# Four readout tiles per state on ScalarE, with the sum over states in adding DMA transfers

**Profile.** How to read it: one execution, slowest core, us unless ns; L and a number is a source line. 1 busy time by engine, 2 the same in 40 slices (tenths; PEclk the granted TensorE clock), 3 DMA queues, 4 the chain that set the end, 5 groups by cost and what they waited for, 6 DMA issues and landing times.

```text
span 1543.5 us, 29771 instructions
## 1 busy us (share of the span) xinstructions
PE 1290.5 (84%) x10740; PEld 1116.3 (72%) x10740; DVE 1275.5 (83%) x2807; ACT 895.4 (58%) x1918; POOL 1295.3 (84%) x638
## 2 busy tenths in 40 slices
PE   2454969889897988889898988989798988989996
PEld 1334857868786877878787786868687787878884
DVE  3867997989898898989899898989899898989540
ACT  2666666575656657565665747566665757564211
POOL 2999978999989899989989898998999899987022
PEclk9956979999999999999999999999999999999997
DMA  4231303325161413416160332516151331512132
GB/s 159 96 151 42 152 29 108 100 103 148 42 207 42 145 64 139 111 50 200 42 200 27 140 91 93 156 42 207 42 152 57 144 106 65 171 42 57 43 83 69
DMA packets 75093, 159.03 MB, mean 103 GB/s; under 512 B 7425, under 2 KB 57794, under 8 KB 66498
## 3 DMA queue, kind: packets, MB, share of 16 engines
q1 hardware_dynamic: 74946, 157.12, 31.8%
HBM read 113.58 MB, written 9.44 MB: 80 GB/s over the span
## 4 chain that ended last, share of the span: by engine, by line
PE 33%; DVE 25%; issue 14%; ACT 11%; POOL 10%; DMA 6%; SPq 1%; DVEq 0%; ACTq 0%; POOLq 0%
PE mb L1112 17%; DVE h L865 11%; PE hT L1099 5%; POOL yside L479 5%; DMA late<-rw_rows 4%; DVE acc L909 3%; ACT ytmp L586 3%; PE mb L1131 3%; PE mb L1121 3%; POOL mixT L491 3%; POOL v L468 2%; DMA rw_rows<-rwT 2%; DVE y L889 1%; ACT norm L692 1%; PE mb L1228 1%
## 5 line engine op out<-in xcount | busy, mean ns | idle before, releaser
L865 DVE TENSOR_TENSOR_SCAN h<-abar,v 128x512 f32<-128x512 f32 x512 | 620.0, 1212 | 10.3 <-POOL v L468 8.7
L1112 PE MATMUL mb<-whi,xhi 128*128 128x192 f16 x2048 | 514.7, 251 | 95.2 <-ACT acc L633 36.5
L572 ACT ACTIVATE abar<-dt,negA 128x512 f32<-128x512 f32 x480 | 333.8, 696 | 390.4 <-DVE h L865 386.7
L468 POOL TENSOR_TENSOR v<-u,bb 128x1024 f32<-128x1024 f32 x224 | 528.1, 2362 | 4.7 <-DMA u<-u_next 4.4
L1112 PE MATMUL mb<-whi,xlo 128*128 128x192 f16 x2048 | 514.6, 251 | 0.0
L1112 PE MATMUL mb<-wlo,xhi 128*128 128x192 f16 x2048 | 514.4, 251 | 0.0
L479 POOL TENSOR_TENSOR yside<-yside,ytmp 128x768 f32<-128x768 f32 x224 | 413.4, 1845 | 104.6 <-ACT ytmp L586 103.1
L909 DVE SCALAR_TENSOR_TENSOR acc<-mb,rws,acc 128x192 f32<-128x192 f32 x896 | 313.4, 407 | 86.9 <-PE mb L1112 86.6
L1099 PE MATMUL hT<-ident,h 128*128 128x128 f32 x2048 | 296.3, 293 | 102.6 <-ACT ytmp L586 49.1
L1099 PEld LDWEIGHTS hT<-ident,h 128*128 128x128 f32 x2048 | 249.3, 152 | 132.7 <-DVE h L865 98.6
L1112 PEld LDWEIGHTS mb<-whi,xhi 128*128 128x128 f16 x2048 | 204.7, 100 | 107.2 <-ACT acc L633 40.2
(11 more groups left out here) (134 smaller groups left out, 1265.7 us busy)
## 6 DMA issues: line engine op xcount, KB each, us to landing
bb<-b_rows SPq DMA_DIRECT2D x64, 1024.0 KB, 8.5
late<-rw_rows SPq DMA_DIRECT2D x64, 512.0 KB, 7.6
xt<-x_dram SPq DMA_DIRECT2D x16, 512.0 KB, 5.8
dt<-dt_next SPq DMA_DIRECT2D x16, 512.0 KB, 6.8
u<-u_next SPq DMA_DIRECT2D x16, 512.0 KB, 7.5
late<-x2a SPq DMA_DIRECT2D x16, 512.0 KB, 2.9
late<-late SPq DMA_DIRECT2D x16, 512.0 KB, 3.8
out_dram<-outt SPq DMA_DIRECT2D x16, 512.0 KB, 2.9
```

The lines of the kernel that those rows point to most:

```text
L468: g.tensor_tensor(v[:, n % 4], src[:], bb[:, n, :].unsqueeze(1).broadcast_to([P, CH, L]), ALU.mult).then_inc(v_done, 1)
L572: a.activation(abar[half][:], src[:, half, :], ACT.Exp, scale=negA[:, half, n:n + 1]).then_inc(abar_done, 1)
L865: w.tensor_tensor_scan(h[:, n % 2, half, :], abar[half][:], v[:, n % 4, half, :], 0.0, ALU.mult, ALU.add).then_inc(scan_done, 1)
L1112: ins = m.matmul(dst, s[:, xs, c, t * P:(t + 1) * P], wt[:, c, e * QKV:(e + 1) * QKV], start=j == 0, stop=j == len(parts) - 1)
```

**Old kernel.**

- time of the profiled execution: 1545.29 us
- its span: 1543.5 us
- TensorE busy: 1290.5 us (84%)
- VectorE busy: 1275.5 us (83%)
- GpSimd busy: 1295.3 us (84%)
- ScalarE busy: 895.4 us (58%)
- DMA, mean rate over the span: 103 GB/s
- granted TensorE clock, mean: 0.949

**Reference program.**

```python
def step(h, inp):
    x_t, dt_t, B_t, C_t = inp
    A_bar = jnp.exp(dt_t[:, :, None] * A)
    h = A_bar * h + dt_t[:, :, None] * B_t[:, None, :] * x_t[:, :, None]
    y_t = jnp.einsum('bdn,bn->bd', h, C_t)
    return (h, y_t)
...
return y + x * D_param
...
x = x + _L0_attn_ref(_layernorm(x, axis=-1), ...)
x = x + _L0_ffn_ref(_layernorm(x, axis=-1), ...)
```

**Change tried.** ScalarE scales all four row tiles of states 0 to 14. GpSimd's first add of a batch (state 0) takes four tiles and starts from y_next; for states 1 to 14 it issues a DMA transfer from ytmp to yside that adds on arrival. Each such transfer waits until the one before has landed. VectorE reads out only the last state, with all four tiles from yside. In GpSimd's order the add of a state now stands before the product v of the same step.

```diff
-READ_ORDER = [(n, k) for n in range(NS) for k in range(2) if k == 0 or n not in OFF]
+READ_ORDER = [(NS - 1, k) for k in range(2)]
...
+def added(b, n):
+
+    return 16 * (b * (SCALES - 1) + n)
...
-        ytmp = sb("ytmp", [P, 2, T - 1, D])
-        yside = sb("yside", [P, T - 1, D])
+        ytmp = sb("ytmp", [P, 2, T, D])
+        yside = sb("yside", [P, T, D])
...
                 if n == 0:
 
                     wait(pool, read_out, i * READS)
+                    g.tensor_tensor(yside[:], y_next[:], ytmp[:, n % 2], ALU.add).then_inc(first_c, 1)
                 else:
-                    wait(pool, added_c, scaled(i, n) - 1)
-                g.tensor_tensor(yside[:], y_next[:, 1:4, :] if n == 0 else yside[:], ytmp[:, n % 2],
-                                ALU.add).then_inc(added_c, 1)
+
+                    if n == 1:
+                        wait(pool, first_c, i + 1)
+                    wait(pool, added_c, added(i, n - 1))
+                    g.dma_start(yside[:], ytmp[:, n % 2], accum_op=ALU.add).then_inc(added_c, 16)
...
+                        if n - 2 in OFF:
+                            add_c(i, n - 2)
                         if n + 2 < NS:
                             b_times_u(i, n + 2, u)
-                        if n - 2 in OFF:
-                            add_c(i, n - 2)
...
-                            if "scan" in on:
-                                wait(pool, read_out, read_by_vector(i, 0, 0))
...
-                wait(act, added_c, i * SCALES + max(n - 1, 0))
-                for t in (2, 3, 1):
-                    if t == 1:
-
-                        act.wait_ge(read_out, read_by_vector(i, n, 0))
-                    ins = a.activation(ytmp[:, n % 2, t - 1, :], hT[t // 2][:, t % 2 * D:(t % 2 + 1) * D], ACT.Copy,
+                if n == 2:
+                    wait(act, first_c, i + 1)
+                elif n > 2:
+                    wait(act, added_c, added(i, n - 2))
+                else:
+                    wait(act, added_c, added(i, 0))
+                for t in range(T):
+                    ins = a.activation(ytmp[:, n % 2, t, :], hT[t // 2][:, t % 2 * D:(t % 2 + 1) * D], ACT.Copy,
                                        scale=(c_next if n < 2 else ccur)[:, t, n:n + 1])
                 ins.then_inc(scaled_c, 1)
...
-            def readout(i, n, k):
-
+            def readout(i, k):
+
+                n = NS - 1
                 dve.wait_ge(hT_full, i * 2 * NS + 2 * n + k + 1)
...
+                    dve.wait_ge(added_c, added(i + 1, 0))
+                for t in (2 * k, 2 * k + 1):
+                    ins = w.scalar_tensor_tensor(out=x2a[:, t, :], in0=hT[k][:, (t % 2) * D:(t % 2 + 1) * D],
+                                                 scalar=ccur[:, t, n:n + 1], in1=yside[:, t, :],
                                                  op0=ALU.mult, op1=ALU.add)
                 ins.then_inc(read_out, 1)
...
-                    j, m = (i, n - 1) if n >= 1 else (i - 1, NS - 1)
-                    reads = "scan" in (on if n >= 1 else before)
+                    reads = "scan" in before and n == 0
...
-                    if (n - 1) % NS in OFF:
+                    if n > 0:
                         wait(pe, scaled_c, scaled(i, n - 1))
-                    if k == 0 or (n - 1) % NS not in OFF:
+                    else:
                         wait(pe, read_out, read_by_vector(i, n - 1, k))
```

More of the change, by code:

```diff
@@ L198, in scan_attention_kernel @@
         u = sb("u", [P, CH, L])
-        y = sb("y", [P, D])
         ccur = sb("ccur", [P, T, NS])
@@ L267, in scan_attention_kernel @@
         read_out = sem("read_out")
-        scaled_c, added_c = sem("scaled_c"), sem("added_c")
+        scaled_c, first_c, added_c = sem("scaled_c"), sem("first_c"), sem("added_c")
         act_proj = sem("act_proj")
@@ L866, in scan @@
                                      ALU.mult, ALU.add).then_inc(scan_done, 1)
-            def readout(i, n, k):
+            def readout(i, k):
+                n = NS - 1
                 dve.wait_ge(hT_full, i * 2 * NS + 2 * n + k + 1)
[L871 to L875, removed]
+                if k == 0:
+                    if i > 0:
+                        dve.wait_ge(act_proj, step(ACT_PROJ, "xh", i - 1))
+                        dve.wait_ge(x2b_moved, i * 16)
                     dve.wait_ge(c_moved, (i + 1) * 16)
[L877 to L890, removed]
+                    dve.wait_ge(added_c, added(i + 1, 0))
+                for t in (2 * k, 2 * k + 1):
+                    ins = w.scalar_tensor_tensor(out=x2a[:, t, :], in0=hT[k][:, (t % 2) * D:(t % 2 + 1) * D],
+                                                 scalar=ccur[:, t, n:n + 1], in1=yside[:, t, :],
                                                  op0=ALU.mult, op1=ALU.add)
@@ L1004, in one @@
                     if reads:
-                        readout(j, m, 0)
+                        readout(i - 1, 0)
                     if "scan" in on:
                         scan(i, n, 1)
-                    if reads and m not in OFF:
-                        readout(j, m, 1)
+                    if reads:
+                        readout(i - 1, 1)
                     experts = EXPERTS_AT.get(n, []) if "project" in on else []
```

**Outcome.** The kernel now needs 22.2% more time.

The changed kernel takes 1882.74 us (median of 4 runs, 1874.31 to 1888.38) against 1540.22 us before: a ratio of 1.2218 (95% interval 1.2158 to 1.2278), 343 us or 21 us per batch. The forecast was 1560 us in a range of 1485 to 1680. Times of several runs are medians of those in the fast state; the one run in the slow state, 1843.62 us of the kernel with two sums, is left out.

A forecast was written before the change was run, and what follows sets the result against it. VectorE and GpSimd bound each batch's first stretch, TensorE leads the second; a serial chain of adds opposes the saving. Per batch 5.5 us lost against 4 won, some 1.5 us x 16 = 24 us: 1560 us, range 1485 to 1680.

The forecast's parts named there:

- GpSimd gets free, and the loss can only come from the transfers: GpSimd, each batch: 14 adds of 1.85 us (25.8 us) go, 14 issues of about 1 us stay; serial transfers oppose the gain.
- A lone add lands 5.2 us after its issue begins: Adding transfer on idle DMA engines: 4.2 us, about 5.2 us with issue, barely fitting a state's 5.9 us average.
- the bytes' 1.3 us: Plain 512 KB copy: 1.3 us of its 2.9 us landing is bytes at some 390 GB/s; target reading makes it 4.2.
- In a burst an add takes 7 to 8 us, and two bursts per batch cost 2 us each beyond the slack of two states: Second stretch of each batch: transfers may take 7 to 8 us in DMA bursts; two bursts lose 2 us each.
- The 4 us forecast: Second stretch of each batch: the loss expected from two DMA bursts at 2 us each.
- The other transfers are not touched: Rest of the DMA traffic: the prediction's sum holds no term for other transfers landing later.
- 3 us per batch won on VectorE, 1 us on GpSimd, in the full first stretch: Batch's first stretch, VectorE (38.6 of 40.7 us) and GpSimd (39.2) nearly full: 4 us won per batch.
- The batch's end loses 1.5 us: End of each batch, where the last add stands before VectorE's final readout: 1.5 us lost.

**Why the prediction was wrong.**

The main cause: the sum over states became a serial chain of DMA transfers on engines that, in the second half of each batch, also carry the broadcasts, and about half of the loss is that traffic in the way. With the two large broadcasts cut to a sixteenth and nothing else changed, the kernel took 1696 us instead of 1883: 186 of the 343 us, 11.6 us per batch, and the 14 landings of a batch took 12.7 us less. With the single sum also split into two it took 1640 us. The kernel before was not run with cut broadcasts, so what the cut would have saved there is open.

- *GpSimd gets free, and the loss can only come from the transfers*: right. GpSimd fell from 84% to 59% busy, and with the adds put back on GpSimd, and only the readout left on ScalarE, the kernel took 1615 us: 268 of the 343 us hang on the transfers.
- *A lone add lands 5.2 us after its issue begins*: about right. It was 4.5 us, issue included, at the least, 4.9 us in the median. The prediction added the bytes' 1.3 us once more for reading the target, and the load did double: 2.76 us of all 16 engines per add against 1.35 us for a plain copy of the same size. The Trainium skill (DMA: Bandwidth & Descriptors, Anatomy of one DMA — SWDGE (gpsimd) path) fits a GpSimd-issued transfer as 2.0 us plus bytes over 436 GB/s, an estimate of 3.2 us for a 512 KB copy; the plain copies here landed in 3.0 us (median).
- *In a burst an add takes 7 to 8 us, and two bursts per batch cost 2 us each beyond the slack of two states*: this is the step that failed. Landings in the bursts were 6.6 to 10.1 us in the batch read (up to 12.5 us in the run), about four of them per batch, and there was no slack to absorb them: a ytmp buffer is indeed free for two states, but all adds go into one sum, so each waits for the one before, and a late one delays all that follow. The 4 us forecast were 11.6 us by the kernel with cut broadcasts, and 19 us by the landings over 4.5 us in one batch of the trace. The prediction had the bursts in its own rows (a 9 there means 90% or more, not the 99% that it says) and priced one transfer in each of two bursts, not a row of them.
- *The other transfers are not touched*: taken for granted by the sum, and wrong. The adds nearly doubled the DMA share, 32% to 61%. A 32 KB store of gate weights landed in 9.1 us instead of 4.2 (medians). With two sums instead of one, so that long landings of adds fit, the kernel still took 1819 us: this store, beside broadcasts and adds, took 13.5 us in the batch read and held up the mixing and the last adds of the batch.
- *3 us per batch won on VectorE, 1 us on GpSimd, in the full first stretch*: not there. From the batch's first add to the issue of that of state 5 the kernel before took 26.1 us, the changed one 30.4 us, and the kernel with two sums and cut broadcasts, where GpSimd hardly waits for landings (45 us in the run), 26.6 us; medians of the middle eleven batches are 25.7, 28.4 and 26.6 us. A likely reason, not tested by a run: VectorE stands in a loop with TensorE's turn and ScalarE's readout, and of what it loses (0.46 us per state) ScalarE gains most in the same loop (three tiles 1.18 us, four 1.55 us).
- *The batch's end loses 1.5 us*: right in kind, half the size of what came. From the last add to the next batch's first it was 11.0 us before and 14.1 us after, 3.1 us more, as the last add lands in 4.9 us where GpSimd's took 1.8 us: 49 us over the run. With plain copies, the last landing in 2.9 us, it was 12.1 us.

One cost was not forecast and is easily overlooked: GpSimd's own work got slower. Its product v, the same instruction before and after, took (page of the kernel before, of the changed one, and of the one with plain copies in place of adds):

```profile
L468 POOL TENSOR_TENSOR v<-u,bb 128x1024 f32<-128x1024 f32 x224 | 528.1, 2362 | 4.7 <-DMA u<-u_next 4.4
L472 POOL TENSOR_TENSOR v<-u,bb 128x1024 f32<-128x1024 f32 x224 | 592.0, 2679 | 0.0
L472 POOL TENSOR_TENSOR v<-u,bb 128x1024 f32<-128x1024 f32 x224 | 529.5, 2368 | 4.1
```

In the changed kernel's trace, 20 products with no add under way took 2.36 us (median), 222 with one under way throughout 2.66 us; why is open. The product is 7% of the chain of waits, 126 us, so this is some 15 us of the loss, an estimate (126 us x 0.32 / 2.68); it may lie within the terms that follow.

Put together, 186 us are the other traffic, 49 us the batch's end, and 94 us the one chain: 57 us measured when it was split with the broadcasts cut, and 37 us (2.3 us x 16) that the split's own extra additions on VectorE gave back. That is 329 of 343 us, a sum of terms that were not all measured alone. The 49 and 37 us are read from batches of the traces (by medians 45 and 37), and the 57 us from runs between which the kernel before differed by 8 us; no kernel was run with the last add alone taken off the DMA engines. The granted TensorE clock fell from 0.949 to 0.882, and was 0.918 with both cuts; TensorE is 12% of the chain of waits in the changed kernel, 226 us, so the lower clock would account for some 16 us if all of them ran at it, an estimate (226 x (1 - 0.882 / 0.949)). Whether it fell because TensorE waited longer was not tested.

**What to carry to other kernels.**

Before work moves from a busy engine to DMA, see whether the transfers depend on each other, and whether every one of them lands within a step even while the largest burst of other traffic runs: price the chain by landings in the burst, not on idle engines. A mean DMA share of 0.3 can hide stretches at 90% or more, and new traffic is also paid by small transfers that stood on the path before. Before a saving on a 95% busy engine is counted, look whether its work merely moves to another engine of the same loop.

**What the runs showed of the hardware.**

- An adding SBUF-to-SBUF transfer of 512 KB costs all 16 engines 2.76 us, a copy 1.35 us; its issue occupies GpSimd for 0.91 us, that of a copy for 0.59 us.
- While an adding transfer is under way, an elementwise product of 128x1024 on GpSimd took 2.66 us instead of 2.36 us, with adds of 512 KB and of 128 KB alike; beside plain copies it took 2.37 us.
- Beside broadcasts of 512 KB and 1 MB an add lands in about 10 us whether it has 128 KB (9.6 us) or 512 KB (10.1 us), though it comes from another engine's queue; a 32 KB store from the broadcasts' own queue took 13.5 us. The Trainium skill (DMA: Bandwidth & Descriptors, Issuing engines are not separate DMA queues) says that transfers of all issuers run on the same 16 engines and interleave; these landings agree, and show that a small one is late all the same.
